# First attention of a four-stage transformer kernel: scores and maxima of two heads as pairs of 64-row matmuls

## The chip, the cores and the metric

The kernel runs on the 8 cores of one Trainium2 chip. Each core computes two of the 16 batch elements by itself; nothing is exchanged. The time is that of the slowest core, in microseconds (us), the median of several executions. A profile comes from one execution, traced on its slowest core, here core 1.

Each core has five engines with an instruction queue of their own: TensorE (PE; its weight loads are listed apart as PEld), VectorE (DVE), ScalarE (ACT), GpSimd (POOL) and SyncE (SP), which here only starts DMA transfers. An engine works through its own queue in order and waits for the others at semaphores.

## The reference

The whole is a tower of five stages on a [1024, 64] activation `h` per batch element: an embedding by a small Fourier transform, causal attention with 8 heads of 8 channels (the "first attention"), a mixture of 16 experts, attention with 4 heads of 16 channels, and a slice attention. The change is in the first attention:

```python
qkv = layernorm(h) @ w_qkv + b_qkv
q, k, v = split(qkv)                        # 8 heads of 8 channels
att = einsum('bhqd,bhkd->bhqk', q, k) / sqrt(8)
att = where(causal, att, -inf)              # a query sees itself and earlier keys
att = softmax(att, axis=-1)
h = h + (att @ v) @ w_proj + b_proj
```

## The kernel before

**Tiling.** All phases work in one program; `a0` and `a1` in the orders below are the first attention of batch elements 0 and 1, `m0`, `m1` the experts, `c0`, `c1` the second attention, `t` the embedding and `s` the last stage. Queries and keys are stored as three bf16 parts each, whose six products give the f32 product to enough digits; with 8 channels that makes 6 x 8 = 48 rows, and three further rows hold the (split) maximum of each query on the query side and ones on the key side, R = 51. So a matmul of 51 rows gives scores less their maxima.

**Storage.** `PACK = 2` heads share the 128 partitions of `qs`, one from partition 0, one from 64. In `ks` each head has a slot of its own with zeros in the other head's half, so that a matmul over all 128 rows picks its own head. Four memsets on GpSimd (L505, L506) clear both tensors at the start. Queries and keys of the first half of batch element 0 don't go through DRAM: TensorE spreads them with a selecting matmul (`expand`, L686), and ScalarE (L557, L561) and VectorE (L804, L808) evict them, keys in two halves. All others are stored into `stack` in DRAM (L457) and fetched from there (L401, L402).

**Steps.** A *unit* is 4 heads by 512 queries; there are 4 per batch element, 8 in all. Per unit:
- *maxima*: TensorE makes scores with queries on the output partitions (`maximum`, L599), adds the causal mask by a matmul of a mask with the identity where the block is on the diagonal (L602), and VectorE reduces each to a maximum (L747). The banks rotate over three (`plan.bank`), and the matmul waits for the reduction of the bank's last user (`max_done`). The first half of the queries takes 16 diagonal maxima of 128 to 512 columns a unit, the second half 16 more of 512 columns without mask.
- *parts and rows*: five short VectorE steps (L759 to L769), a transpose (L608), a ScalarE copy (L514) and a DMA (`send_rows`, L411) put the maxima into rows 48 to 50 of `qs`.
- *scores, exponentials, products*: for each block of 128 keys, TensorE makes the scores of 4 heads again, with keys on the output partitions (`score`, L647, mask L650), into three banks in rotation; ScalarE exponentiates them (L530); TensorE multiplies the four with the values (`products`, L628), as four 32-column tiles.
- *sec, divide*: the outputs are transposed (L722) and divided by the sum (L826, L833); later projected (L737).

**Order.** Each engine's sequence is written out by hand in a table (`TENSOR_ORDER`, `VECTOR_ORDER` and so on), where `a0.max.2.4` is the fifth maximum of batch element 0's third unit. Nothing else orders the work; before the change a `max` or `score` entry is one head.

## Time and profile before

| | us |
|---|---|
| median of 3 executions (465.25 to 466.48) | 465.46 |
| profiled execution | 465.97 |
| its span on core 1, the slowest | 464.2 |
| spans of the other seven cores | 456.9 to 463.3 |
| TensorE busy | 433.9 (93%) |
| VectorE busy | 317.7 (68%) |
| ScalarE busy | 250.3 (54%) |
| GpSimd busy | 92.8 (20%) |

The span goes from the first to the last instruction of the core; the execution's own time is 1.8 us longer. "Busy" counts a matmul from its start until its modelled end, about 0.17 us after its last column, so TensorE can be busy in a stretch and yet have short gaps between starts. A row of the grouped view reads: line, engine, operation, output<-inputs, shapes, count | busy time, mean ns of one | idle time of the engine just before them and what ended it. `64*128` means that a matmul uses 64 rows and 128 columns of the array.

### The profile page before, as it was taken

To read this page: it belongs to the slowest core of one execution; us is meant where nothing else is said; L and a number is where in the kernel's file an instruction comes from. 1 tells how busy PE (TensorE), PEld (TensorE's weight loads), DVE (VectorE), ACT (ScalarE), POOL (GpSimd) and SP (SyncE) were. 2 spreads that over 40 slices of the span, in tenths; PEclk is the share of its full clock that TensorE was granted. 3 is DMA by queue.
4 is the path that set the end of the run, shared out by engine and by line. 5 is a ranking of instruction groups with operands and counts; after the bars stand their busy time and mean duration, and the time that the engine had idled before them with its cause. 6 is when DMAs were issued, how large, how long until landed. Compare 5 with 4: busy or idle time off the path is not lost.

```text
span 464.2 us, 7518 instructions; the slowest of 8 cores (456.9 to 464.2 us)
## 1 busy us (share of the span) xinstructions
PE 433.9 (93%) x2754; PEld 180.0 (39%) x2754; DVE 317.7 (68%) x690; ACT 250.3 (54%) x531; POOL 92.8 (20%) x101
## 2 busy tenths in 40 slices
PE   8988989999999998999999799999999999979996
PEld 4644544554454433332233111323333322334653
DVE  4249899799898450762453867699699961968931
ACT  1351544757668886545355001497745779745621
POOL 9151441700002000200161000053000000452500
PEclk9998899999999999999999856999999999989999
DMA  7806820433001000000005400014600000000011
GB/s 225 278 13 127 210 84 2 113 95 68 4 1 40 2 1 2 0 1 0 0 2 124 153 1 0 1 39 121 199 12 3 0 2 0 2 0 1 2 24 23
DMA packets 18486, 22.96 MB, mean 49 GB/s; under 512 B 7219, under 2 KB 15195, under 8 KB 18194
## 3 DMA queue, kind: packets, MB, share of 16 engines
q1 hardware_dynamic: 18018, 21.31, 17.1%
q0 software_dynamic: 432, 1.18, 0.8%
q8 instruction: 22, 0.36, 0.3%
q14 instruction: 14, 0.11, 0.1%
HBM read 16.30 MB, written 6.13 MB: 48 GB/s over the span
## 4 chain that ended last, share of the span: by engine, by line
PE 76%; DVE 10%; ACT 5%; DMA 3%; issue 2%; POOL 1%; SPq 1%; ACTq 0%; DVEq 0%; POOLq 0%
PE banks L628 13%; PE banks L599 12%; PE banks L647 12%; DVE attn_mxp L747 7%; PE banks L1038 6%; PE banks L1044 6%; ACT attn_probs L530 3%; PE banks L221 2%; PE banks L1357 2%; PE banks L1343 2%; PE banks L1478 2%; PE banks L1459 2%; PE banks L1027 1%; PE banks L650 1%; DMA attn_ks<-attn_stack 1%
## 5 line engine op out<-in xcount | busy, mean ns | idle before, releaser
L747 DVE TENSOR_REDUCE attn_mxp<-banks 128x1 f32<-128x512 f32 (+3 forms) x320 | 175.5, 602 | 28.2 <-PE banks L599 17.1
L530 ACT ACTIVATE attn_probs<-banks 128x512 f32<-128x512 f32 (+3 forms) x320 | 149.1, 538 | 54.8 <-PE banks L628 29.5
L599 PE MATMUL banks<-attn_ks,attn_qs 99*128 99x512 bf16 (+4 forms) x320 | 105.1, 374 | 8.4 <-DVE attn_mxp L747 5.1
L647 PE MATMUL banks<-attn_qs,attn_ks 99*128 99x512 bf16 (+4 forms) x320 | 93.9, 352 | 3.1 <-ACT attn_probs L530 1.5
L628 PE MATMUL banks<-attn_probs,attn_v 128*32 128x512 f32 (+3 forms) x640 | 72.1, 538 | 0.3 <-ACT attn_probs L530 0.2
L971 ACT ACTIVATE moe_hs<-banks 128x512 f32<-128x512 f32 x64 | 35.1, 595 | 62.4 <-PE banks L1038 59.4
L599 PEld LDWEIGHTS banks<-attn_ks,attn_qs 128*128 128x128 bf16 (+1 forms) x320 | 30.3, 99 | 74.2 <-DVE attn_mxp L747 53.2
L647 PEld LDWEIGHTS banks<-attn_qs,attn_ks 128*128 128x128 bf16 (+1 forms) x320 | 29.5, 98 | 60.5 <-ACT attn_probs L530 42.9
L1135 DVE TENSOR_TENSOR moe_xg<-norm_xt,banks 128x512 f32<-128x512 f32 x32 | 21.9, 683 | 26.6 <-PE banks L1027 22.4
L1038 PE MATMUL banks<-moe_xg,moe_w 64*128 64x512 f32 x128 | 38.0, 671 | 1.6 <-ACT moe_hs L971 1.5
L75 POOL TENSOR_TENSOR norm_stat<-norm_stat,norm_mhalf 128x4 f32<-128x4 f32 x16 | 16.4, 1029 | 111.4 <-DVE norm_stat L63 111.4
L1044 PE MATMUL banks<-moe_hs,moe_w 128*64 128x512 f32 x128 | 34.8, 642 | 0.0
L602 PE MATMUL banks<-attn_mask,identb 128*128 128x128 bf16 x128 | 27.3, 229 | 0.0
L650 PE MATMUL banks<-attn_mask,identb 128*128 128x128 bf16 x128 | 26.2, 222 | 0.0
L1238 POOL TENSOR_TENSOR sl_wn<-sl_es,sl_rs 128x512 f32<-128x512 f32 x16 | 16.7, 1051 | 44.6 <-DVE sl_rs L1494 44.6
L628 PEld LDWEIGHTS banks<-attn_probs,attn_v 128*32 128x32 f32 x640 | 13.8, 108 | 25.0 <-issue 16.0
L75 POOL TENSOR_TENSOR moe_ystat<-moe_ystat,norm_mhalf 128x4 f32<-128x4 f32 x4 | 4.1, 1035 | 95.4 <-DVE moe_ystat L63 95.4
L1555 DVE TENSOR_REDUCE sl_mx<-banks 128x8 f32<-128x512 f32 x16 | 10.8, 677 | 14.1 <-PE banks L1478 14.0
L1281 ACT ACTIVATE sl_wt<-banks 128x512 f32<-128x512 f32 x16 | 9.5, 596 | 13.0 <-PE banks L1357 12.7
L1038 PEld LDWEIGHTS banks<-moe_xg,moe_w 64*128 64x128 f32 x128 | 10.2, 192 | 15.3 <-issue 12.0
L221 PE MATMUL banks<-tok_x,tok_mw 128*64 128x256 f32 x128 | 15.0, 388 | 0.0
L602 PEld LDWEIGHTS banks<-attn_mask,identb 128*128 128x128 bf16 x128 | 13.1, 102 | 1.7
(190 smaller groups left out, 484.7 us busy)
## 6 DMA issues: line engine op xcount, KB each, us to landing
tok_x<-tok_x_dram SPq DMA_DIRECT2D x4, 576.0 KB, 9.2
attn_stack<-attn_parts SPq DMA_DIRECT2D x11, 192.0 KB, 3.0
tok_x<-tok_x_dram SPq DMA_DIRECT2D x4, 512.0 KB, 10.1
moe_w<-moe_w_dram SPq DMA_DIRECT2D x2, 1024.0 KB, 8.7
attn_qs<-attn_stack SPq DMA_DIRECT2D x4, 396.0 KB
attn_ks<-attn_stack SPq DMA_DIRECT2D x4, 396.0 KB
attn_stack<-attn_parts SPq DMA_DIRECT2D x11, 128.0 KB, 2.9
attn_qs<-attn_stack SPq DMA_DIRECT2D x6, 192.0 KB, 4.2
```

The lines of the kernel that those rows point to most:

```text
L221: r = pe.matmul(quarters[64 * k:64 * k + 64, th, nh].rearrange("p n v -> p (n v)"), mw[:, k, j, :], xs[b][:, th, 8 * nh + k:8 * nh + k + 8 ...
L530: act_e.activation(probs[:, GH * slot + j, 0:w], scores_t[:, n % SCORES, 0:w], ACT.Exp, scale=SCALE).then_inc(exp_done, 1)
L599: r = pe.matmul(out[:, 0:w], qs[b][0:K, qt // QT, hh // PACK, P * (qt % QT):P * (qt % QT) + P], ks[b][0:K, kh, hh, 0:w], start=True, stop= ...
L602: r = pe.matmul(out[:, w - P:w], identb[:], mask[:, 0, :], start=False, stop=True)
L628: r = pe.matmul(out_t[32 * j:32 * j + 32, q0 - 512 * qh:512], vv[b][:, kt, h0 + j, :], probs[:, GH * slot + j, 0:w], start=(kt == 0), stop ...
L647: r = pe.matmul(into, ks[b][0:K, kt // 4, h0 + j, P * (kt % 4):P * (kt % 4) + P], qs[b][0:K, qh, (h0 + j) // PACK, q0 - 512 * qh:512], sta ...
L650: r = pe.matmul(into[:, 0:P], identb[:], mask[:, 1, :], start=False, stop=True)
L747: dve.tensor_reduce(mxp[:, k % 4, j, qt % QT, kh:kh + 1], banks[:, plan.bank[n], 0:w], AX.X, ALU.max)\
L971: a.activation(hs[:, n % HS, :], zb(n), ACT.Relu).then_inc(relu_done, 1)
L1038: pe.matmul(zb(2 * n + a), w1[side, arg, :], xg[side, n % XG, :], start=True, stop=True)\
L1044: r = pe.matmul(yb[side, :], w2[:, arg, :], hs[:, (2 * n + a) % HS, :], start=False, stop=(arg == E - 1), skip_group_check=True)
L1135: dve.tensor_tensor(xg[:, n % XG, :], norm.xt[b][:].rearrange("p t q -> p (t q)"), wb, ALU.mult)\
```

## The change

Two heads of the first attention become a pair of matmuls on 64 rows each, rows 0 to 63 and 64 to 127, for the maxima and for the scores. A `max` or `score` entry of the order is now one pair in this attention (`PACK = 2`) and still one head in the second (`PACK = 1`). The maxima use the 48 rows of products alone. The zeros in `ks` go, so `ks` has 4 slots instead of 8, key evictions of the expansion are whole and all on ScalarE, query evictions all on VectorE, and the four memsets go. The mask is added in two 64-row parts per head, with a half identity that is stored twice, once with its halves swapped, so that each head's two parts run on its own side. A pair's wait is that of its second member. All tables of order are new, those of the later stages too.

```diff
-            elif what == "consts":
-                for i in range(2):
-                    pool.memset(qs[i][:].bitcast(F32), 0.0).then_inc(s_zero, 1)
-                    pool.memset(ks[i][:].bitcast(F32), 0.0).then_inc(s_zero, 1)
...
                 side, t = expand_plan(arg)
+                act_e.wait_ge(ex_ready, arg + 1)
                 if side:
-                    act_e.wait_ge(s_pick, 32)
-                    act_e.wait_ge(s_zero, 4)
-                    act_e.wait_ge(ex_ready, arg + 1)
-                    act_e.activation(ks[0][0:C, 0, 2 * t], banks[0:C, EX_BANKS[arg % 3], :], ACT.Identity,
-                                     bias=ones3[0:C, 0:1]).then_inc(ex_act, 1)
-                elif t % 2 == 0:
-                    act_e.wait_ge(ex_ready, arg + 1)
+                    act_e.activation(ks[0][:, 0, t], banks[:, EX_BANKS[arg % 3], :], ACT.Identity,
+                                     bias=ones3[:, 0:1]).then_inc(ex_act, 1)
+                else:
                     act_e.activation(qs[0][:, 0, t], banks[:, EX_BANKS[arg % 3], :], ACT.Copy).then_inc(ex_act, 1)
...
-        def maximum(k, m):
-            n = plan.before[k] + m
-            out, before = banks[:, plan.bank[n], :], plan.bank_before[n]
-            if before is not None:
-                pe.wait_ge(max_done, before + 1)
...
-            r = pe.matmul(out[:, 0:w], qs[b][0:K, qt // QT, hh // PACK, P * (qt % QT):P * (qt % QT) + P],
-                          ks[b][0:K, kh, hh, 0:w], start=True, stop=not diag)
+        def maximum(k, i):
+            pair = range(PACK * i, PACK * i + PACK)
...
+            for m in pair:
+                n = plan.before[k] + m
+                outs.append(banks[:, plan.bank[n], :])
+                before = plan.bank_before[n]
+            if before is not None:
+                pe.wait_ge(max_done, before + 1)
+            fetched_rows(k, qt, kh)
+            D = 6 * hd
+            for a, m in enumerate(pair):
+                hh = h0 + maxima[k][m][2]
+                r = pe.matmul(outs[a][:, 0:w],
+                              qs[b][64 * a:64 * a + D, qt // QT, hh // PACK, P * (qt % QT):P * (qt % QT) + P],
+                              ks[b][64 * a:64 * a + D, kh, hh // PACK, 0:w], start=True, stop=not diag)
+                if not diag:
+                    r.then_inc(max_ready, 1)
             if diag:
-                r = pe.matmul(out[:, w - P:w], identb[:], mask[:, 0, :], start=False, stop=True)
-            r.then_inc(max_ready, 1)
+                for part in range(2):
+                    for a in range(PACK):
+                        side, low = slice(64 * a, 64 * a + 64), 64 * (part ^ a)
+                        r = pe.matmul(outs[a][:, w - P + low:w], half_ident[side, part], mask[side, part, 0, low:P],
+                                      start=False, stop=part == 1)
+                        if part:
+                            r.then_inc(max_ready, 1)
...
-            if n >= SCORES:
-                pe.wait_ge(exp_done, n + 1 - SCORES)
+            if n + PACK > SCORES:
+                pe.wait_ge(exp_done, n + PACK - SCORES)
+            for a in range(PACK):
+                rows, t = slice(64 * a, 64 * a + R), (h0 + j + a) // PACK
+                r = pe.matmul(scores_t[:, (n + a) % SCORES, 0:w], ks[b][rows, kt // 4, t, P * (kt % 4):P * (kt % 4) + P],
+                              qs[b][rows, qh, t, q0 - 512 * qh:512], start=True, stop=not diag)
...
-            attn["ks"] = [sb(f"attn_ks{i}", [P, 2, 8, T // 2], BF16, scope) for i in range(2)]
+            attn["ks"] = [sb(f"attn_ks{i}", [P, 2, 4, T // 2], BF16, scope) for i in range(2)]
...
 SYNC_ORDER = """
-t0.load t0.x.0-1 a0.loads.0-1 t0.ones t1.x.0 a0.loads.2 t1.x.1 a0.loads.3 a0.fill a0.stack.1 a0.fetch.1 a0.rows.0
+t0.load t0.x.0-1 t0.ones t1.x.0 a0.loads.0 a0.loads.3 t1.x.1 a0.loads.1-2 a0.stack.1 c0.loads a0.fill a0.fetch.1
```

Three places of the new order follow.

The first is TensorE in the masked part of batch element 1's third unit, around its maxima of 256 and 384 columns. `attn_ks,attn_qs` are matmuls for maxima, `attn_qs,attn_ks` those for scores. Before:

```order
L599 MATMUL banks<-attn_ks,attn_qs 128x384
L602 MATMUL banks<-attn_mask,identb 128x128
L647 MATMUL banks<-attn_qs,attn_ks 128x512
L650 MATMUL banks<-attn_mask,identb 128x128
L599 MATMUL banks<-attn_ks,attn_qs 128x384
L602 MATMUL banks<-attn_mask,identb 128x128
L599 MATMUL banks<-attn_ks,attn_qs 128x384
L602 MATMUL banks<-attn_mask,identb 128x128
L599 MATMUL banks<-attn_ks,attn_qs 128x512
```

And now:

```order
L595 MATMUL banks<-attn_ks,attn_qs 128x384 x2
L604 MATMUL banks<-attn_mask,attn_half_ident 128x128
L604 MATMUL banks<-attn_mask,attn_half_ident 128x64 x2
L604 MATMUL banks<-attn_mask,attn_half_ident 128x128
L653 MATMUL banks<-attn_qs,attn_ks 128x384 x2
L661 MATMUL banks<-attn_mask,attn_half_ident 128x64
L661 MATMUL banks<-attn_mask,attn_half_ident 128x128 x2
L661 MATMUL banks<-attn_mask,attn_half_ident 128x64
L595 MATMUL banks<-attn_ks,attn_qs 128x384 x2
L604 MATMUL banks<-attn_mask,attn_half_ident 128x128
L604 MATMUL banks<-attn_mask,attn_half_ident 128x64 x2
L604 MATMUL banks<-attn_mask,attn_half_ident 128x128
```

Each maximum or score with its one mask has become a pair with four shorter ones, and pairs of maxima and of scores take turns. In this set of 16 maxima, products and transposes stand between other pairs in the same way.

The second is SyncE's queue from the stores of the second half of batch element 0 on. Before:

```order
L457 DMA attn_stack<-attn_parts 64x512
L401 DMA attn_qs<-attn_stack 48x4x512
L402 DMA attn_ks<-attn_stack 48x4x512
L401 DMA attn_qs<-attn_stack 48x4x512
L402 DMA attn_ks<-attn_stack 48x4x512
L411 DMA attn_qs<-attn_mrows 3x8x128 x2
```

And now:

```order
L451 DMA attn_stack<-attn_parts 64x512
L414 DMA attn_wqk<-attn_wqk_dram 128x256
L414 DMA attn_bqk<-attn_bqk_dram 128x1
L414 DMA attn_wv<-attn_wv_dram 128x128
L414 DMA attn_bv<-attn_bv_dram 128x64
L414 DMA attn_wp<-attn_wp_dram 128x128
L414 DMA attn_bp<-attn_bp_dram 128x64
L417 DMA attn_stack<-attn_mfill_dram 2x12x512 x2
L425 DMA attn_ks<-attn_mfill_dram 3x4x512 x6
L398 DMA attn_qs<-attn_stack 48x4x512
L399 DMA attn_ks<-attn_stack 48x4x512
```

The second attention's eight loads (formerly ten, issued late in the first attention) and the six fills (formerly ahead of the stores) now stand between the stores and the fetch; the rows of maxima follow behind the fetch as before.

The third is TensorE in the experts of batch element 1, where the second attention begins (`ident,attn_xn` its transposes, `attn_xt,attn_wqk` its projection, the rest the experts). Before:

```order
L1038 MATMUL banks<-moe_xg,moe_w 128x512 x2
L1044 MATMUL banks<-moe_hs,moe_w 64x512 x4
L661 MATMUL banks<-ident,attn_xn 128x128 x2
L1027 MATMUL banks<-moe_gt,moe_sel 128x512
L669 MATMUL banks<-attn_xt,attn_wqk 128x256 x2
L1038 MATMUL banks<-moe_xg,moe_w 128x512 x2
```

And now:

```order
L1051 MATMUL banks<-moe_hs,moe_w 64x512 x4
L1045 MATMUL banks<-moe_xg,moe_w 128x512 x2
L674 MATMUL banks<-ident,attn_xn 128x128 x2
L1034 MATMUL banks<-moe_gt,moe_sel 128x512
L682 MATMUL banks<-attn_xt,attn_wqk 128x256 x2
```

The transposes now come behind two experts' second products instead of three.

## Rows read from the trace of the kernel before

**Rows 1.** The page, busy time, share of the span and instructions.
```profile
PE 433.9 (93%) x2754; PEld 180.0 (39%) x2754; DVE 317.7 (68%) x690; ACT 250.3 (54%) x531; POOL 92.8 (20%) x101
```

**Rows 2.** Stretches: length; PE, PEld, DVE, ACT, POOL busy; granted clock; DMA.
```profile
34.00:47.00 13.00, 11.10 (x76) 6.24 (x73) 12.50 (x33) 2.14 (x5) 2.31 (x3) 0.87 0.60 125
...
62.00:157.80 95.80, 94.92 (x775) 46.50 (x775) 84.39 (x200) 63.32 (x151) 16.42 (x18) 1.00 0.16 39
...
163.50:182.00 18.50, 17.34 (x145) 6.12 (x142) 6.15 (x26) 15.87 (x39) 0.00 (x0) 1.00 0.01 2
```

**Rows 3.** Who waited for whom, DVE, 62 to 158: us, times, longest.
```profile
DVE attn_mxp L747 <- PE banks L602: 7.6, 13, 2.2
DVE attn_mxp L747 <- PE banks L599: 2.4, 6, 0.6
```

**Rows 4.** Matmuls of 64 rows: timeline at 30 us; the page's group.
```profile
30.23 1.47 PE L686 MATMUL banks<-attn_parts,attn_pickq 64*128 64x512 bf16 x9
...
L1038 PE MATMUL banks<-moe_xg,moe_w 64*128 64x512 f32 x128 | 38.0, 671 | 1.6 <-ACT moe_hs L971 1.5
```

**Rows 5.** Timeline (start, length) of PE at 113 us.
```profile
113.01 0.59 PE L599 MATMUL banks<-attn_ks,attn_qs 128*128 128x512 bf16 x2
...
113.97 1.06 PE L628 MATMUL banks<-attn_probs,attn_v 128*32 128x512 f32 x8
```

**Rows 6.** Groups by shape, PE, 62 to 157.8 us.
```profile
L599 PE MATMUL banks<-attn_ks,attn_qs 128*128 128x512 bf16 x78 | 26.1, 381 | 0.3 <-DVE attn_mxp L747 0.2
L647 PE MATMUL banks<-attn_qs,attn_ks 128*128 128x512 bf16 x72 | 23.0, 380 | 0.8 <-DMA attn_qs<-attn_mrows 0.8
...
L599 PE MATMUL banks<-attn_ks,attn_qs 128*128 128x384 bf16 x24 | 7.3, 329 | 0.3 <-DVE attn_mxp L747 0.2
L647 PE MATMUL banks<-attn_qs,attn_ks 128*128 128x384 bf16 x20 | 5.9, 329 | 0.0
```

**Rows 7.** Timeline of PE at the first maximum.
```profile
33.76 0.22 PE L599 MATMUL banks<-attn_ks,attn_qs 128*128 128x128 bf16 x1 [0.88 <-DVE attn_qs L808]
33.82 0.22 PE L602 MATMUL banks<-attn_mask,identb 128*128 128x128 bf16 x1
```

**Rows 8.** Chain of waits (start, length) at the first maxima.
```profile
34.05 0.02 issue
34.07 0.30 DVE attn_mxp L747
34.38 0.05 issue
```

**Rows 9.** Timeline of DVE, reductions of four widths in the first unit.
```profile
34.07 0.69 DVE L747 TENSOR_REDUCE attn_mxp<-banks 128x1 f32<-128x128 f32 x3 [0.45 <-PE banks L602]
...
35.17 1.09 DVE L747 TENSOR_REDUCE attn_mxp<-banks 128x1 f32<-128x256 f32 x3
...
36.63 1.95 DVE L747 TENSOR_REDUCE attn_mxp<-banks 128x1 f32<-128x384 f32 x4
...
38.49 2.48 DVE L747 TENSOR_REDUCE attn_mxp<-banks 128x1 f32<-128x512 f32 x4
```

**Rows 10.** Second attention, first maxima: chain of waits; timeline of PE.
```profile
258.09 4.88 DVE attn_mxp L747 x8
...
263.02 1.21 PE L599 MATMUL banks<-attn_ks,attn_qs 99*128 99x512 bf16 x2 [0.21 <-DVE attn_mxp L747]
...
268.60 1.21 PE L599 MATMUL banks<-attn_ks,attn_qs 99*128 99x512 bf16 x2 [0.19 <-DVE attn_mxp L747]
```

**Rows 11.** Timeline: the last memset; the key expansion's evictions on DVE.
```profile
8.40 3.52 POOL L506 MEMSET attn_ks<- 128x4096 f32 x1
...
31.18 1.43 DVE L804 TENSOR_SCALAR attn_ks<-banks,attn_ones 64x512 bf16<-64x512 f32 x2 [1.87 <-PE banks L686]
```

**Rows 12.** Timeline of SyncE's DMA queue.
```profile
32.77 1.99 SPq L457 DMA_DIRECT2D attn_stack<-attn_parts  x3
...
43.47 1.61 SPq L411 DMA_DIRECT2D attn_qs<-attn_mrows  x2
```

## What it will do to the time

> **What bounds the kernel now.** I read the page first, then the table of stretches, then who waits for whom inside the first attention, and last single instructions.
>
> The page shows TensorE busy through 93% of the span [rows 1], so whatever takes work from TensorE looks promising. The first attention runs from about 34 us (first maximum) to about 182 us (last exponential), and cut there the stretches say more [rows 2]. From 62 to 157.8 us, where the maxima end, TensorE is busy in 94.9 of 95.8 us, but VectorE in 84.4 too, ScalarE in 63.3. TensorE ends most waits, with VectorE only 11 us behind it. The waits agree: there the maxima's reductions (L747) sat idle 7.6 + 2.4 = 10.0 us for TensorE [rows 3]. From 163.5 to 182 us ScalarE is busy in 15.9 of 18.5 us: the exponentials of the last four heads, which can't start before their maxima are known, set the end. So the chain is: last maximum (157.8), its row through ScalarE and a DMA (until 163.5), 18.5 us of exponentials, then the mixture of experts. A gain must come from an earlier last maximum or a shorter tail.
>
> **Scores and maxima on half the rows.** Before, each matmul of L599 and L647 of this attention uses 128 rows, half of the keys' being zeros. Now two heads run on 64 rows each. Do two such tiles run together? At 30.23 us nine bf16 matmuls of 64 rows and 512 columns took 1.47 us from first start to last end [rows 4]. One after the other, at the 0.21 us from start to start of full-height ones (two in 0.59 us [rows 5], one lasting 0.38 [rows 6]), they need 8 x 0.21 + 0.38 = 2.1 us. They alternate sides except at the end, so sides overlap. The experts' f32 matmuls of 64 rows do so too: 128 of 0.671 us, 86 us together, occupy 38.0 us [rows 4]. A full pair thus costs 0.22 us for 0.43. From 62 to 157.8 us there are 78 + 72 full maxima and scores, and 24 + 20 of 384 columns, as many of 256 and of 128 [rows 6]: 150 x 0.213 + 44 x (0.16 + 0.107 + 0.053) = 46 us, of which half goes, 23 us of TensorE's time. The mask matmuls start 0.055 us apart (33.82 after 33.76 [rows 7]); a pair had two (0.11 us) and now has four, two per side, again about 0.11: nothing gained. The products of probabilities and values (L628, 1.06 us for four heads [rows 5]) are unchanged. TensorE falls from 95 to about 72 us there, so VectorE becomes the bound.
>
> **The most this can give.** With VectorE never idle, the last maximum comes 10.0 us sooner [rows 3]; its reductions keep their number and widths. The Trainium skill, "TensorEngine Tiling (Array Packing)", section PSUM Bottleneck, says the same in general: tiling makes TensorE faster but not the emptying of PSUM, which may then limit. By that rule the saving ends at VectorE's 84.4 us and not at TensorE's 72; the trace agrees.
>
> **What the pairs cost: a shallower buffer.** The maxima rotate over three banks. Before, matmul n needed reduction n-3 to be over, and two more reductions covered it. A pair n, n+1 needs reduction n-2, the first of the pair before, and only the second one covers it. Is one enough? From a reduction's end to TensorE's start is 0.05 us (34.37 to 34.42 [rows 8]); from a matmul's end to the reduction 0.02 (34.05 to 34.07 [rows 8]). Reductions follow each other every 0.205, 0.335, 0.465 and 0.60 us at 128, 256, 384 and 512 columns (three in 0.69, three in 1.09, four in 1.95, four in 2.48, less the last one's 0.28 to 0.68) [rows 9], overlapping by 0.08.
> - Without mask: 0.05 + 0.38 + 0.02 = 0.45 us, covered by 0.52. No loss, 0.07 to spare. The second attention shows just this: with two banks, eight reductions from 258.09 take 4.88 us, 0.61 each [rows 10].
> - With mask: 0.05 + 0.055, 0.11, 0.16 or 0.21 for the score + 0.055 for the first mask + 0.22 for the second + 0.02 = 0.40, 0.45, 0.51, 0.56, covered by 0.125, 0.255, 0.385, 0.52. A loss of 0.27, 0.20, 0.12 and 0.04 a pair; two pairs of each make 1.3 us for the 16 masked maxima of a unit.
>
> A unit is four heads by half the queries; each of the 8 has 16 masked maxima, four of them 16 full ones as well. TensorE must moreover put products (1.06 us) between pairs, which just fits the 1.2 us of a full pair, but not a narrower one or one that holds a pair of scores besides. VectorE's other work between maxima hides some. I stepped through the second batch element's third unit in the new order with these durations: its 8 full pairs lose 0.35 us, its 8 masked ones 1.1. After 62 us come four full and six masked sets: 4 x 0.35 + 6 x 1.1 = 8.0 us of new idle time for the 10.0 that go. Gain 2.0 us. Bounds: a gain of 10.0 if other work covers all; a loss of 4 if six masked sets lose 1.3 and each of 33 products (132 scores of [rows 6], four to a product) costs 0.2: 7.8 + 6.6 = 14.4.
>
> **The tail.** Scores rotate over three banks too, so ScalarE gets the same shallower buffer. It idles 18.5 - 15.9 = 2.6 us there now [rows 2]. Products compete less, narrow pairs lose. I take a gain of 0.5; bounds +2.5 and -1.
>
> **The opening.** The key expansion's evictions go from eight of 64 rows to four of 128, all on ScalarE, and the queries' four all go to VectorE: there four of 0.76 us and two casts become four casts, about 1.7 us less (two of the first in 1.43 us [rows 11]). GpSimd's memsets end at 11.9 us and their first user is that eviction at 31.18 [rows 11]: taking them away gives nothing. Against the 1.7 stand 2 x 1.3 us of masked pairs in the first two units, where VectorE is almost always busy (12.50 of 13.00 us [rows 2]). SyncE now issues the second attention's eight loads (about 0.5 us each) and the six fills between the stack's stores, done at 34.8, and the fetch; the first row of maxima left at 43.47 [rows 12]. The queue would be free for it at about 45 us, and the row, behind VectorE's work, is ready at about 47: covered. If not, TensorE stands at the first score with maxima queued behind it. And the clock: it was already granted at half for a part of this stretch (0.87 on average [rows 2]), and less work on TensorE makes that likelier. A full pair's cycle is then 1.39 us for 1.20 (five pairs start from 263.02 to 268.60 [rows 10]). 1.7 - 2.6 is a loss of 0.9; I take 1.0. Bounds 1 gain, 4 loss.
>
> **The rest.** The experts and both later stages keep their instructions, in another order. The second attention's first reduction is at 258.09 [rows 10], behind a chain of projections and DMAs; its transposes now come one expert's second product sooner (about 1.2 us, if it takes what the first ones take: 38.0 us for 32 [rows 4]), and one fewer expert stands ahead of the maxima on VectorE. I take 1.0 us gained; bounds 3 gained, 2 lost, since a new order can open a wait.
>
> **Sum**, against the profiled execution, 465.97 us with a span of 464.2: 2.0 + 0.5 - 1.0 + 1.0 = 2.5 us less, 463.5. The median before, 465.46, is 0.5 under the profiled one: 463.0 us, 0.5% faster.
>
> **The rivals.**
> 1. Faster: the covers work everywhere. All of it gives 10.0 + 0.5 - 1.0 + 1.0 = 10.5 us, 455 us; with half of the 8.0 covered, 459. For it: VectorE runs 50 other instructions from 62 to 157.8 us (200 less 150 [rows 2, 6]), and the new order spreads them. Against: six of these stood in the masked set that I stepped through, and it lost 1.1 all the same. Chance 0.2.
> 2. Slower: the shallow buffer costs more than the idle time it replaces. Each product meets a masked cycle or one with scores, the 4 us from above are lost, and the opening loses 1 to 3: 466 to 471 us, about 468. It decides once new idle time after 62 us passes 10 us, 2 us a unit. For it: TensorE still has 72 us of work in some 86, strictly in turn. Chance 0.2.
> 3. Slower, by the clock: TensorE's work thins, and half the clock is granted over long stretches of the first attention. 10 us at half then do the work of 5: each such stretch costs up to 5 us, 468 to 473. Against: in the tail, where TensorE waits for ScalarE, the clock was 1.00 (2.4 GHz) [rows 2]; it fell where TensorE did one full matmul per 0.6 us [rows 10]. Chance 0.07.
> 4. The change doesn't do what it says: the two sides run in turn. TensorE keeps its 95 us and loses cover: about 470 us. [Rows 4] speak against it. Chance 0.03.
>
> **How the numbers follow.** The forecast, 460.5 to 465.5, has 0.5. A measurement tells about 0.3%, 1.4 us, from no change. Of the 0.5, 0.3 lie below 464.1 and 0.2 within; the first rival adds 0.2 to faster (0.49 rounded down for its edge), the others 0.3 to slower, less 0.05 for mild cases that end within. Faster 0.49, same 0.25, slower 0.26. For 8 in 10 the range takes in most of rivals 1 and 2: 456.5 to 470.
>
> **What would show it.** In the changed profile: matmuls of 48 and 51 rows starting in pairs; the last maximum at about 156 us; 8 us of idle time ahead of the reductions after 62 us, most of it before those of 128 and 256 columns; the last exponential near 179.5 us; 3 to 7 us at half clock before 60 us; the second attention's first reduction at about 255.5 us. A last maximum near 150 us is the first rival's, after 159 the second's; a clock below 1.00 between 62 and 180 us the third's. The forecast is wrong, too, if the stages after 182 us change by more than 3 us.

## The result, and the profile after

The changed kernel takes 474.33 us (median of five runs, 472.88 to 495.81); the kernel before, run on the same chip, 465.46. The ratio is 1.0167, 95% interval [1.0135, 1.0199]: about 8 us slower, where 2.5 us faster was forecast and 470 was the end of the range. (Some runs of both kernels are lengthened by a lower clock on one die; ratios leave them out, so medians and ratios of one kernel need not agree.)

The page of the changed kernel, busy time and two rows of the 40 slices (11.8 us each), then the clock row of the kernel before:

```profile
PE 421.4 (89%) x3010; PEld 170.0 (36%) x3010; DVE 320.4 (68%) x688; ACT 252.4 (53%) x529; POOL 81.8 (17%) x97
...
PE   8986788888989887999998979998999999879996
...
PEclk9995555999999999999999866998999999988999
```

```profile
PEclk9998899999999999999999856999999999989999
```

TensorE's busy time did fall, from 433.9 us [rows 1], although its matmuls ran at half clock in slices 4 to 7. Before, those slices held two short falls. The stretches of [rows 2], now on core 5, and one more to the last maximum (length; PE, PEld, DVE, ACT, POOL busy; granted clock; DMA share; GB/s):

```profile
34.00:47.00 13.00, 9.04 (x56) 4.53 (x55) 9.86 (x27) 1.68 (x3) 0.02 (x1) 0.58 0.55 130
62.00:157.80 95.80, 83.73 (x942) 36.03 (x942) 83.21 (x194) 62.22 (x149) 16.44 (x17) 0.90 0.19 48
163.50:182.00 18.50, 15.24 (x151) 5.95 (x149) 8.84 (x33) 15.48 (x37) 0.00 (x0) 1.00 0.01 2
...
85.00:165.10 80.10, 70.26 (x824) 29.80 (x826) 71.35 (x165) 59.11 (x134) 13.78 (x15) 1.00 0.18 42
```

Two things stand out. From 34 to 47 us VectorE, busy in 12.50 of 13.00 us before [rows 2], is busy in 9.86: the opening is no longer VectorE's. And the clock is 0.58 there. The stretch from 36 to 80 us on two cores of the changed kernel and on one of the kernel before:

```profile
core 0: us, PE busy (x) PEld busy (x) DVE busy (x) ACT busy (x) POOL busy (x), PEclk, DMA share, GB/s
36.00:80.00 44.00, 33.27 (x315) 14.15 (x310) 34.74 (x83) 15.37 (x39) 10.67 (x15) 0.66 0.37 105
...
core 5: us, PE busy (x) PEld busy (x) DVE busy (x) ACT busy (x) POOL busy (x), PEclk, DMA share, GB/s
36.00:80.00 44.00, 35.00 (x264) 14.53 (x266) 31.66 (x75) 13.71 (x33) 10.64 (x15) 0.50 0.39 105
```

```profile
core 5: us, PE busy (x) PEld busy (x) DVE busy (x) ACT busy (x) POOL busy (x), PEclk, DMA share, GB/s
36.00:80.00 44.00, 39.92 (x291) 19.32 (x290) 42.18 (x100) 17.93 (x47) 12.63 (x17) 0.96 0.38 110
```

VectorE did 75 instructions in the time in which it did 100. Its waits say for whom. Changed kernel, 31 to 85 us, then 85 us to its last maximum; and the kernel before, 34 to 76 us, then to its last maximum (engine, line waited for: us in total, times, longest):

```profile
DVE attn_mxp L761 <- PE banks L604: 9.0, 18, 1.4
DVE attn_mxp L761 <- PE banks L595: 3.4, 5, 1.0
DVE attn_qs L815 <- PE banks L699: 1.8, 2, 0.9
...
DVE attn_mxp L761 <- PE banks L604: 5.9, 17, 1.1
DVE attn_mxp L761 <- PE banks L595: 0.8, 3, 0.4
```

```profile
DVE attn_mxp L747 <- PE banks L602: 0.5, 1, 0.5
DVE attn_qs L808 <- PE banks L686: 0.3, 1, 0.3
DVE attn_mxp L747 <- PE banks L599: 0.2, 1, 0.2
...
DVE attn_mxp L747 <- PE banks L602: 7.6, 13, 2.2
DVE attn_mxp L747 <- PE banks L599: 1.9, 5, 0.6
```

Late, at full clock, the waits fell from 9.5 to 6.7 us, as meant. Early they grew from 1.0 to 14.2 us. How it begins, PE and DVE of core 5 (start, length, instruction, idle before and its releaser):

```profile
32.48 0.23 PE L595 MATMUL banks<-attn_ks,attn_qs 48*128 48x128 bf16 x2 [0.38 <-DVE attn_mxp L761]
32.55 0.25 PE L604 MATMUL banks<-attn_mask,attn_half_ident 64*128 64x128 bf16 x4
33.18 0.28 PE L595 MATMUL banks<-attn_ks,attn_qs 48*128 48x256 bf16 x2 [0.38 <-DVE attn_mxp L761]
...
35.41 0.34 PE L595 MATMUL banks<-attn_ks,attn_qs 48*128 48x384 bf16 x2 [0.52 <-DVE attn_mxp L761]
...
36.48 0.50 PE L595 MATMUL banks<-attn_ks,attn_qs 48*128 48x384 bf16 x2 [0.65 <-DVE attn_mxp L761]
```

```profile
32.83 0.49 DVE L761 TENSOR_REDUCE attn_mxp<-banks 128x1 f32<-128x128 f32 x2 [0.21 <-PE banks L604]
33.59 0.75 DVE L761 TENSOR_REDUCE attn_mxp<-banks 128x1 f32<-128x256 f32 x2 [0.26 <-PE banks L604]
...
35.86 1.02 DVE L761 TENSOR_REDUCE attn_mxp<-banks 128x1 f32<-128x384 f32 x2 [0.18 <-PE banks L604]
37.17 1.02 DVE L761 TENSOR_REDUCE attn_mxp<-banks 128x1 f32<-128x384 f32 x2 [0.29 <-PE banks L604]
```

The two engines take turns: a pair, then two reductions, then a pair. TensorE idles 0.4 to 0.65 us ahead of each pair shown, VectorE 0.2 to 0.3. At 36.1 us on this core the clock falls to 1.2 GHz and stays there for 44.4 us. In the kernel before it fell on this core at 36.1 us too, but was back at 39.5; in its profiled execution every core has such a short fall, from 33 to 37 us on or from 47, cores 1 and 6 have a second, at 48 and 60 us, and each time the clock is back. So the fall itself is not new; what is new is that it lasts. Core 5 of the kernel before, then of the changed kernel:

```profile
35.00:40.00 5.00, 4.79 (x28) 2.29 (x28) 4.99 (x14) 0.00 (x0) 2.07 (x3) 0.66 0.59 152
40.00:45.00 5.00, 4.83 (x36) 3.28 (x36) 4.68 (x14) 1.03 (x3) 0.00 (x0) 1.00 0.87 157
```

```profile
35.00:40.00 5.00, 3.30 (x25) 2.29 (x26) 4.01 (x9) 0.00 (x0) 0.00 (x0) 0.61 0.45 119
40.00:45.00 5.00, 3.62 (x19) 1.42 (x19) 3.78 (x12) 0.69 (x1) 0.00 (x0) 0.50 0.57 131
```

At half clock the same eight products take 1.93 us for 1.07:

```profile
57.66 1.93 PE L632 MATMUL banks<-attn_probs,attn_v 128*32 128x512 f32 x8
...
124.73 1.07 PE L632 MATMUL banks<-attn_probs,attn_v 128*32 128x512 f32 x8
```

**The ledger.** This table gives, for each kernel's profiled execution, the mean over the eight cores: the first maximum's reduction, then the time from there to the start of the 17th, from that to the 33rd, and so on, to the end of the 192nd and last, to the last exponential, to the second attention's first maximum, and to the end; the mean span; the time at a clock below full in the first 200 us; and the ratio with its interval. All times in us, from the traces.

```
kernel            first  ->17  ->33  ->65  ->97 ->192  ->exp  ->2nd  ->end   span   low  ratio
before             33.9  12.8   8.5  18.8  21.3  61.5   23.5   76.7  203.1  460.1   5.1
after              32.6  15.4  10.2  25.7  20.5  60.3   24.3   75.2  204.7  468.9  41.8  1.0167 [1.0135, 1.0199]
before_pairwait    33.9  18.4  10.4  19.8  24.1  69.0   23.4   76.9  202.9  478.8  20.1  1.0406 [1.0365, 1.0446]
before_48rows      33.9  19.8  16.4  22.9  25.2  74.8   23.9   77.0  205.6  499.5  45.2  1.0815 [1.0742, 1.0887]
orders_as_before   33.7  18.5  14.7  25.9  25.0  72.7   31.3   77.0  203.4  502.2  72.1  1.1053 [1.1011, 1.1095]
rest_as_before     32.7  15.5  10.2  25.5  20.6  60.2   24.5   80.8  204.2  474.3  42.3  1.0364 [1.0333, 1.0396]
single_waits       32.9  13.9   8.8  25.9  21.0  60.1   24.2   75.2  204.1  466.1  41.0  1.0134 [1.0052, 1.0216]
warm_open*         32.9  13.5   9.6  26.3  20.9  60.2   24.4   75.2  205.5  468.5  26.7  1.0128 [1.0031, 1.0225]
warm_more          32.8  13.6  11.1  22.7  22.8  60.4   25.0   75.4  203.4  467.2   6.0  1.0211 [1.0120, 1.0302]
warm_scores        32.8  13.5   9.8  22.9  22.4  60.7   24.6   75.2  204.4  466.4   9.8  1.0172 [1.0122, 1.0223]
single_warm_rest   32.8  12.6  10.8  23.9  22.4  59.9   24.4   81.0  203.7  471.4  20.1  1.0253 [1.0209, 1.0298]
warm_lean          32.8  13.6  10.9  22.5  22.1  60.2   24.5   75.2  203.8  465.6   6.4  1.0176 [1.0127, 1.0224]
single_open        32.8  13.3   9.3  23.3  21.3  59.8   24.2   75.2  203.1  462.1  14.5  1.0086 [1.0052, 1.0120]
single_k2          33.1  13.3   9.3  22.6  21.9  60.7   24.4   75.1  203.7  464.0   9.0  1.0113 [1.0069, 1.0156]
single_lean        33.0  13.3   9.6  21.3  20.8  59.8   24.2   75.2  201.7  458.9   1.3  1.0039 [1.0010, 1.0068]
single_lean_c      32.9  13.3   9.6  22.0  20.7  59.8   24.2   75.2  202.9  460.5   3.0  1.0023 [1.0002, 1.0044]
before_c_dup       33.5  12.8   8.7  18.5  21.3  61.5   23.5   77.0  202.9  459.7   4.7  1.0004 [0.9983, 1.0025]
* without cores 2 and 3, whose granted clock was 0.81 or 0.50 from 22 to 182 us
```

After against before: 1.3 us won up to the first maximum, 2.6 + 1.7 lost to the 33rd, 6.9 lost to the 65th, 0.8 + 1.2 won to the last, 0.8 lost in the tail, 1.5 won and 1.6 lost behind it. The sum is 8.8 us; all of it arises between 33 and 85 us. What stands behind the second attention's first maximum varies with the execution: in the changed kernel it took 202.7 us on core 1 and 207.3 on core 5, which had the clock at half for 1 and 10 us of its last 150.

One execution stands for each kernel in this table. Over all the executions that the ratios rest on, the mean span of the cores is 459.8 us before, 468.9 for the changed kernel, 465.3 for single_waits, 465.5 for warm_lean, 462.5 for single_open and 461.3 for single_lean. The row of single_lean is the fastest of its eight executions (458.9; the others 460.8 to 462.4).

### The profile page after: what moved, and what is told of

Its sections match the earlier page's. It is cut to its first block, busy times and chain, and to the rows that moved or that the text cites. A ratio compares the mean times of both kernels' runs of the same rounds, so it can differ in the third digit from the quotient of the medians.

```text
span 471.7 us, 8010 instructions; the slowest of 8 cores (465.8 to 471.7 us)
## 1 busy us (share of the span) xinstructions
PE 421.4 (89%) x3010; PEld 170.0 (36%) x3010; DVE 320.4 (68%) x688; ACT 252.4 (53%) x529; POOL 81.8 (17%) x97
## 4 chain that ended last, share of the span: by engine, by line
PE 75%; DVE 11%; ACT 8%; issue 3%; DMA 1%; POOL 0%; SPq 0%; ACTq 0%; DVEq 0%
PE banks L632 14%; PE banks L595 11%; PE banks L653 9%; DVE attn_mxp L761 9%; PE banks L1045 7%; PE banks L1051 7%; ACT attn_probs L519 4%; PE banks L221 2%; PE banks L1364 2%; PE banks L1485 2%; PE banks L1350 2%; PE banks L682 2%; PE banks L1034 2%; PE banks L1466 2%; PE banks L604 1%
## 5 line engine op out<-in xcount | busy, mean ns | idle before, releaser
L761 DVE TENSOR_REDUCE attn_mxp<-banks 128x1 f32<-128x512 f32 (+3 forms) x320 | 178.3, 603 | 32.9 <-PE banks L604 14.9
L519 ACT ACTIVATE attn_probs<-banks 128x512 f32<-128x512 f32 (+3 forms) x320 | 151.8, 535 | 61.1 <-PE banks L661 31.7
L595 PE MATMUL banks<-attn_ks,attn_qs 96*128 96x512 bf16 (+4 forms) x320 | 86.1, 399 | 19.6 <-DVE attn_mxp L761 17.7
L653 PE MATMUL banks<-attn_qs,attn_ks 99*128 99x512 bf16 (+4 forms) x320 | 75.3, 369 | 10.6 <-ACT attn_probs L519 9.6
L632 PE MATMUL banks<-attn_probs,attn_v 128*32 128x512 f32 (+3 forms) x640 | 76.8, 560 | 0.1
L595 PEld LDWEIGHTS banks<-attn_ks,attn_qs 48*128 48x128 bf16 (+1 forms) x320 | 22.2, 98 | 78.0 <-DVE attn_mxp L761 66.0
L653 PEld LDWEIGHTS banks<-attn_qs,attn_ks 51*128 51x128 bf16 (+1 forms) x320 | 21.4, 97 | 63.7 <-ACT attn_probs L519 54.8
L604 PE MATMUL banks<-attn_mask,attn_half_ident 64*128 64x128 bf16 (+1 forms) x256 | 18.1, 224 | 0.0
L661 PE MATMUL banks<-attn_mask,attn_half_ident 64*128 64x64 bf16 (+1 forms) x256 | 17.6, 218 | 0.0
L661 PEld LDWEIGHTS banks<-attn_mask,attn_half_ident 64*128 64x128 bf16 x256 | 13.3, 105 | 5.8 <-issue 2.4
```

Of the source, the lines that this page charges most:

```text
L519: act_e.activation(probs[:, GH * slot + j, 0:w], scores_t[:, n % SCORES, 0:w], ACT.Exp, scale=SCALE).then_inc(exp_done, 1)
L595: r = pe.matmul(outs[a][:, 0:w], qs[b][64 * a:64 * a + D, qt // QT, hh // PACK, P * (qt % QT):P * (qt % QT) + P], ks[b][64 * a:64 * a + D, ...
L604: r = pe.matmul(outs[a][:, w - P + low:w], half_ident[side, part], mask[side, part, 0, low:P], start=False, stop=part == 1)
L632: r = pe.matmul(out_t[32 * j:32 * j + 32, q0 - 512 * qh:512], vv[b][:, kt, h0 + j, :], probs[:, GH * slot + j, 0:w], start=(kt == 0), stop ...
L653: r = pe.matmul(scores_t[:, (n + a) % SCORES, 0:w], ks[b][rows, kt // 4, t, P * (kt % 4):P * (kt % 4) + P], qs[b][rows, qh, t, q0 - 512 * ...
L661: r = pe.matmul(scores_t[:, (n + a) % SCORES, 0:high], half_ident[side, part], mask[side, part, 1, 0:high], start=False, stop=part == 1)
```

## The experiments

**Is it the clock?** Two theories: A, the clock falls because TensorE has too little to do, and that costs the time; B, the pairs' waits cost it and the clock is a symptom. The first run gives TensorE work to do while it waits.

```diff
+            if causal and (k, i) < (1, 5):
+                if (k, i) == (0, 0):
+                    pe.wait_ge(*banks_free[0])
+                for _ in range(2):
+                    pe.matmul(banks[:, 0, :], identb[:], mask[:].rearrange("p a b q -> p (a b q)"), start=True, stop=True)
```

> The changed kernel with two 128-row, 512-column products of the mask table into an unused bank behind each of the first 13 pairs of maxima (all of unit 0, pairs 0 to 4 of unit 1). Their results are not read. Theory A (the half clock from 36 us on costs the time, and it falls because TensorE has too little to do between 31 and 48 us): the granted clock stays at 1.00 through most of 36 to 80 us, the 64th maximum ends near 76 to 78 us in place of 80 to 84, and the kernel takes 466 to 469 us against 474.3. Theory B (the pairs' shallow buffer costs the time, the clock is a symptom): each pair waits 0.4 us more behind the added products, and the kernel takes 474 to 478 us. A third outcome, the clock falls all the same some microseconds later, gives 472 to 475 us and says that units 1 to 3 are too thin as well.

The third outcome. The clock held until 47 to 56 us, and the first 32 maxima took 2.5 us less than in the changed kernel; then it fell for 20 to 27 us, and the next 32 took 26.3 us. On three of the six cores it had also been at half from 47 to 50 us, among the last added products, so these hold the clock for the most part and only where they stand. Next, pairs are multiplied once more ahead of the real ones, too:

```diff
+            if causal and 1 <= k < 4:
+                for a, m in enumerate(pair):
+                    hh = h0 + maxima[k][m][2]
+                    pe.matmul(outs[a][:, 0:w],
+                              qs[b][64 * a:64 * a + D, qt // QT, hh // PACK, P * (qt % QT):P * (qt % QT) + P],
+                              ks[b][64 * a:64 * a + D, kh, hh // PACK, 0:w], start=True, stop=True)
```

> The kernel warm_open, and in units 1 to 3 each pair of maxima is multiplied twice, the second time over the first (same values). Theory A: if the clock falls in warm_open behind 48 us, it stays at 1.00 here to 80 us and the kernel takes 466 to 470 us, no more than 2 us over warm_open if the clock held there too. Theory B: TensorE's added 4 to 8 us delay the pairs, and it is slower than the changed kernel, 476 to 480 us.

On core 5 the clock was 1.00 from 36 to 80 us, against the changed kernel's 0.50:

```profile
36.00:80.00 44.00, 34.91 (x402) 15.73 (x403) 37.77 (x90) 16.47 (x42) 10.66 (x15) 1.00 0.37 105
```

The 33rd to the 65th maximum took 22.7 us in place of 25.7, but the doubled products delay the pairs (22.8 us to the 97th for 20.5), and the time did not fall: ratio 1.0211, 1.7 us less on the mean core. A alone is not enough.

**Is it the wait for two banks?** Each head of a pair waits for its own bank (and a masked head's products are issued together, so that two masked heads no longer lie side by side, which gives TensorE some more to do):

```diff
-            if before is not None:
-                pe.wait_ge(max_done, before + 1)
             for a, m in enumerate(pair):
+                before = plan.bank_before[plan.before[k] + m]
+                if before is not None:
+                    pe.wait_ge(max_done, before + 1)
```

> The changed kernel, in which each head of a pair of maxima waits for its own bank and issues its product and mask parts before the other's: the buffer is as deep as in the kernel before, but the two heads of a masked pair no longer lie side by side. Theory B (shallow buffer): VectorE's 0.2 to 0.6 us idle ahead of each pair between 32 and 58 us goes, the 32nd maximum ends 2 to 3 us sooner, and the kernel takes 468 to 471 us. Theory A: what it does to the clock decides. If TensorE's longer busy time holds the clock, as B but to 466 us; if the clock stays at half from 36 us to over 66 us, it takes 472 to 475 us.

The first 32 maxima took 22.7 us in place of 25.6: that much is the wait's (with the order of the mask products, which changed too). But the clock was low for 41 us as in the changed kernel, so the long fall needs no pairwise wait, and the 33rd to the 65th took 25.9. In all 2.8 us on the mean core in the table, 3.6 over all executions; the ratio's interval takes in the changed kernel's.

**Both at once.** warm_lean keeps the pairs' waits and doubles maxima only where it needs to; single_lean has the single waits too.

```diff
-            if causal and 1 <= k < 4:
+            if causal and (1 <= k < 3 or (k == 3 and i < 4)):
```

> The changed kernel with two products of the mask table behind each of the first 13 pairs and with the maxima's pairs doubled only in units 1 and 2 and the first 4 pairs of unit 3 (warm_more doubled all of units 1 to 3). Theory A: the clock stays at 1.00 up to 80 us but for short falls, the 64th maximum ends at 75 to 80 us, and from there to the 96th it takes the 20.5 us of the changed kernel in place of warm_more's 22.8: 466 to 469 us. If more than half of the cores fall to half clock for over 10 us between 50 and 80 us, 470 to 474 us.

> The kernel warm_lean with each head of a pair of maxima waiting for its own bank. Theory A with a share for the buffer: unit 0 and 1 end 1 to 2 us sooner than in warm_lean, 464 to 468 us. Rival: only the clock counts, as warm_lean within 1 us.

Alone, the held clock missed: warm_lean was expected at 466 to 469 us, and took 473.9 in the median although its clock was low for 6.4 us only. With single waits and the clock held the ratio falls from 1.0167 to 1.0039. The four kernels (changed, single_waits, warm_lean, single_lean) are the four cells of one table. Over all executions the mean core gains 3.6 us by single waits, 3.4 by the held clock and 7.6 by both, which is the sum within what executions differ by; it then needs 1.5 us more than in the kernel before. By the slowest core neither remedy alone gives anything that the ratios can tell from noise, and both together give 1.3%. Whether the two causes feed each other, beyond adding up, is not shown. The waits of VectorE from 36 to 80 us, core 5 of single_lean:

```profile
DVE attn_mxp L769 <- PE banks L607: 5.1, 11, 1.2
DVE attn_mxp L769 <- PE banks L599: 0.7, 3, 0.4
```

They are 5.8 us, against 11.1 on the first two lines of the same stretch in the changed kernel; on the same core they are 6.0 in single_waits and 6.6 in warm_lean, so either remedy takes away nearly half of them.

Two smaller doses: single_open has no doubled maximum, single_k2 doubles only unit 2's.

> The kernel single_lean without any doubled maximum: single waits, and two products of the mask table behind each of the first 13 pairs. If the opening decides, the clock holds to 80 us and, with nothing doubled, it is 1 to 3 us faster than single_lean, 463 to 466 us. If units 2 and 3 are too thin as well, the clock falls near 50 to 60 us on most cores for 15 to 30 us and it takes 469 to 473 us.

> The kernel single_lean with the doubled maxima of unit 2 alone (unit 1 and the start of unit 3 are single). If unit 2 is where the clock is decided, it holds as in single_lean, the 64th maximum comes up to 1 us sooner, and the time is 0 to 2 us less, 464 to 467 us. Otherwise one or more cores fall to half clock for 10 us and more, and it takes 468 to 472 us.

single_open: 14.5 us at low clock, 462.1 us, ratio 1.0086; a middling dose with a middling result. Its cores answer a question that the kernels leave open, since they run the same instructions at different clocks. Core 6 and core 7 from 57 to 81 us:

```profile
57.00:81.00 24.00, 20.04 (x225) 9.80 (x225) 22.78 (x53) 14.14 (x37) 8.50 (x8) 1.00 0.21 66
...
57.00:81.00 24.00, 21.11 (x180) 9.28 (x180) 16.25 (x39) 8.55 (x24) 5.95 (x5) 0.51 0.28 92
```

From the 33rd to the 65th maximum cores 2 and 6, at full clock all the time, took 19.4 and 19.7 us, near the 18.8 of the kernel before; core 7, at half for 23.5 us, took 27.3. That is about 3.3 us for 10 at half clock. In the changed kernel core 0 was at half for 8.1 us of this stretch and took 22.4, core 2 for 26.6 and took 27.2: 2.6 us for 10. With 19.9 us at half there in the mean, an estimate of the clock's part in the 6.9 us lost between these maxima is 5.2 to 6.6 us.

single_k2 came out no better than single_open, though its clock was low for less time: it gained 0.7 us to the 65th maximum and lost 1.5 from there to the last, where on cores 1, 3 and 7 the clock was at half for 7 us from about 100 us on and the last 96 maxima took 62.2 us for 59.7. Why it fell there is open. The other way of holding it, score pairs doubled in the first 14 steps (`causal and g < 14`) beside the products of warm_open, missed:

> The kernel warm_open (two products of the mask table behind each of the first 13 pairs), and here the score pairs of the first 14 steps are multiplied twice (same values) in place of the maxima, so that TensorE's added work stands where it would wait for VectorE. Theory A: the clock holds at 1.00 from 36 to over 80 us as in warm_more, and the added work delays the maxima less than the 22 us that warm_more took from the 32nd to the 64th: 19 to 20 us, and the kernel takes 467 to 470 us. Rival: the clock falls again behind 55 us (as in warm_open), 472 to 475 us; or the clock holds and the stretch still takes 22 us, then the loss is not the clock's but the pairs' waits.

Four cores held the clock at full from 52 to 80 us and took 20.2 to 20.6 us from the 33rd to the 65th; two lost it for 17 us at 65 us and took 27.6, and the slowest core sets the time. The same with single waits, one product in place of two, and the old orders behind the first attention:

> All that is suspected taken out at once: each head of a pair of maxima waits for its own bank (single_waits), one product of the mask table behind each of the first 13 pairs and score pairs doubled in the first 14 steps (to hold the clock), and the rest in the order of the kernel before. Theory A with the rest's order: 459 to 464 us, below the kernel before. If the clock is not held: 466 to 470 us. If only the waits or only the rest count, 468 to 472 us.

It failed (ratio 1.0253): one product behind each pair left the clock low for 10 us and more from 40 to 48 us on in seven cores, and from the last exponential to the second attention it took 5.8 us more than the changed kernel, as rest_as_before below.

**What the wait costs by itself.** In the kernel before, only the wait is made that of a pair:

```diff
             out, before = banks[:, plan.bank[n], :], plan.bank_before[n]
+            if causal and m % 2 == 0:
+                before = plan.bank_before[n + 1]
```

> The kernel before, in which the first of every two maxima of the first attention waits for the banks of both, as a pair does; products, orders and everything else stay. If the shallow buffer alone were the loss: 471 to 475 us. Theory A (the wait matters most through TensorE's idle time, which the 128-row products of this kernel fill): VectorE waits 0.1 to 0.3 us more per two maxima in the first 32, the clock falls for 3 to 10 us more than before, and it takes 466 to 470 us. If the wait costs nothing where products are long: 464 to 466 us.

All three expectations were too low: 18.7 us, ratio 1.0406. The wait lowers the clock as well, with the products as long as before: 20.1 us at half in the mean for 5.1, on every core from 33 to 37 us on, for 10 to 24 us. But the cost is not confined to the low clock: from the 65th maximum to the last, at full clock, it takes 93.1 us for 82.8. Its TensorE at 94 us:

```profile
92.31 0.59 PE L601 MATMUL banks<-attn_ks,attn_qs 128*128 128x512 bf16 x2
92.74 0.59 PE L649 MATMUL banks<-attn_qs,attn_ks 128*128 128x512 bf16 x2
94.13 0.39 PE L601 MATMUL banks<-attn_ks,attn_qs 128*128 128x512 bf16 x1 [0.79 <-DVE attn_mxp L749]
```

Two maxima, two scores, then the next two maxima must wait until both banks are free: TensorE stands for 0.79 us, and the score and the products behind them with it. So the order matters, and the next run has the changed kernel's instructions in the old ones (each pair at its second head's place).

> The changed kernel's instructions in the order of the kernel before on all engines: each pair stands where its second head stood; evictions and clearing that no longer exist are left out. If the change's own orders are what thins TensorE's work between 31 and 60 us, the clock stays at 1.00 here and the time is 462 to 468 us. If the pairs as such do it (half the product time in the same stretch of VectorE's reductions), the clock falls near 36 us on all cores as in the changed kernel, and the time is 470 to 476 us.

Far outside both expectations: ratio 1.1053, 502.2 us on the mean core, 72.1 us of the first 200 at low clock, and 97.7 us from the 65th maximum to the last at mostly full clock. The pairs, their waits and the old order together cost 42 us; the new orders take back 33. So the new orders did not bring the half clock: it comes with the pairs and their waits in either order, on all cores, and lasts longer in the old one.

**The rest's order.** Old orders only behind the first attention:

> The changed kernel in which, on every engine, what stands behind the last step of the first attention has the order of the kernel before (experts, second attention, last layer). Theory A (order of the rest costs 2 to 3 us of the loss): from the first gathered product to the first maximum of the second attention the time does not grow, but the 17 expert steps in it take 37.8 us as before in place of 41.7, and the kernel is 2 to 4 us faster than the changed one, 470 to 472 us, with the half clock between 36 and 80 us as before in the changed one. Rival (the rest's order costs nothing, all is lost ahead of it): 474 us, within 1 us of the changed kernel.

The expectation fell: 5.4 us slower than the changed kernel on the mean core, all of it between the last exponential and the second attention (80.8 us for 75.2). The new order there is 1.5 us better than the old one was in its own kernel. My reading, which no run shows, is that the seam between two orders made for different pasts costs more than either.

**Rows without pairs.** In the kernel before, the maxima read 48 rows in place of 128, nothing else:

```diff
+            rows = slice(64 * (hh % PACK), 64 * (hh % PACK) + 6 * hd)
-            r = pe.matmul(out[:, 0:w], qs[b][0:K, ...], ks[b][0:K, kh, hh, 0:w], ...)
+            r = pe.matmul(out[:, 0:w], qs[b][rows, ...], ks[b][rows, kh, hh, 0:w], ...)
```

> The kernel before, in which only the maxima's products are changed: they read the 48 rows of their own head in place of 128 rows of which 64 are zeros in the keys; masks, scores, waits and all orders stay. Two heads' products may then lie side by side where both have been issued. If the clock follows how long TensorE streams (theory A), it streams nearly as long as before up to 60 us, the clock stays at 1.00 but for one or two short falls, and the time is that of the kernel before or 1 to 3 us less, 462 to 466 us. If it follows how many rows are fed, it falls to 0.50 for tens of us near 36 us as in the changed kernel, and the time is 470 to 476 us. Theory B, that only the pairs' waits cost, gives 462 to 466 us too, whatever the clock.

All expectations were too low: it took 39 us more. A piece of its TensorE with no wait in it:

```profile
99.74 0.39 PE L648 MATMUL banks<-attn_qs,attn_ks 128*128 128x512 bf16 x1
100.06 0.39 PE L600 MATMUL banks<-attn_ks,attn_qs 48*128 48x512 bf16 x2
100.38 0.61 PE L648 MATMUL banks<-attn_qs,attn_ks 128*128 128x512 bf16 x2
...
103.74 0.23 PE L600 MATMUL banks<-attn_ks,attn_qs 48*128 48x128 bf16 x1
103.90 0.23 PE L603 MATMUL banks<-attn_mask,identb 128*128 128x128 bf16 x1
104.06 0.23 PE L600 MATMUL banks<-attn_ks,attn_qs 48*128 48x128 bf16 x1
```

A 512-column matmul of one shape follows its like after 0.21 to 0.22 us, but one of another height after 0.32 (99.74 to 100.06); the mask follows its 128-column maximum after 0.16 us, where it was 0.06 [rows 7]. Each change of tile height costs 0.10 us of TensorE, and this kernel changes up to twice per maximum: by an estimate 192 x 0.2 = 38 us of TensorE's time, if none of it were hidden. The clock was at half for 45.2 us of the first 200 besides, so the 39 us are not the changes' alone. The Trainium skill, "TensorEngine Tiling (Array Packing)", section Key Properties, says that changing the tiling mode drains TensorE. The trace agrees in that the next matmul starts 0.10 us late. The changed kernel escapes most of it, since scores, maxima and both masks now run on the same 64-row tiles, and its trace shows no such step between them. What it has left, from the masks to the products, the kernel before had too: there the first product started 0.149 us after a mask for the usual 0.056 (a change of width, `128*128` to `128*32`), here 0.117 for 0.028. The run doesn't settle what the clock follows, since these changes themselves keep TensorE from its work.

**Is a half clock always a loss?** The second attention's maxima come singly, TensorE waits 0.2 us again and again [rows 10], and the clock is at half for 10 to 14 us in the kernel before (24 on core 1), 17 to 21 in the changed one.

Each maximum of that attention's first unit is multiplied once more, ahead of the real one (`not causal and k == 0`), in the kernel before and in single_lean:

> The kernel before, with only the maxima of the second attention's first unit multiplied twice (same values). There the clock is at half for 10 to 14 us from 260 us on, while TensorE waits 0.2 us for VectorE ahead of each maximum. Theory A (too little work between waits lowers the clock, and the fall costs time): the clock holds, the maxima come every 0.60 us in place of 0.70, the expert products in the stretch run at full clock, and the kernel takes 461 to 464 us, 2 to 3 us less than before. Rival: no gain, or 1 to 3 us slower, since the doubled product delays each maximum.

> The kernel single_lean, and the maxima of the second attention's first unit are multiplied twice too, so that the clock may hold where it is at half for 17 us from 270 us on. Theory A: that stretch takes 2 to 4 us less, 461 to 466 us. Rival: the doubled products are no longer hidden behind the reductions (0.2 us of TensorE idle ahead of each), and it is 1 to 3 us slower than single_lean.

The clock held on every core (1.00 from 260 to 275 us on core 0, where it was 0.50 from 262 to 275 before):

```profile
260.00:275.00 15.00, 13.70 (x51) 3.21 (x50) 12.63 (x20) 1.60 (x4) 0.00 (x0) 1.00 0.06 24
```

And nothing was gained: ratio 1.0004 [0.9983, 1.0025], and 1.0023 for 1.0039 in the other pair. From this attention's first maximum to its 33rd the mean core took 25.0 us for 25.5. The two runs can't tell whether the half clock costs nothing there or the doubled products take what the held clock gives. No version of this study beat the kernel before.

## Why the prediction was wrong

- **TensorE's saving: right.** The pairs start side by side (two L595 in 0.39 us where two full-height ones took 0.59). The busy time shows only part of it: from the 65th maximum to the last TensorE is busy in 70.9 of 80.8 us on core 5, before in 82.8 of 82.8, since each short wait hides in the 0.17 us behind a last column. Without these, by an estimate from all its starts and lengths there, its columns take 55 us for 77, some 22 less; forecast were 23 for a stretch of 95.8.
- **The opening: the step that failed.** It was put at 1.0 us lost, bounds 1 gained and 4 lost, and as over before 62 us. To the 33rd maximum, at 55 us before, the loss is 3.0 us; at the 43rd, which came at 62 us before, it is 5.3, past the bounds. The step said that an opening bound by VectorE loses only what one reduction fails to cover, and that TensorE's clock would be low for 3 to 7 us. In fact the same idle time that I priced for VectorE (0.27 and 0.20 us forecast for the first two widths, 0.21 and 0.26 measured) leaves TensorE idle 0.4 to 0.65 us per pair. The clock fell there on all eight cores and stayed low for 31 to 48 us. At half clock neither engine was busy throughout (on core 5, 35.0 and 31.7 us of 44.0), and each waited for the other in a stretch where VectorE had been busy almost all the time. The sum had no term for a half clock beyond that, though it went on for another 4 to 24 us past 62.
- **The full-clock stretch: right where the clock was full, and wrong as forecast.** Forecast from 62 us to the last maximum: 2.0 us gained, 8.0 us of idle time. Measured from the 43rd maximum on: 2.5 us lost, 4.6 of them lost to the 65th, at half clock for the most part, and 2.1 gained from there. That the last comes so near the forecast 2.0 is in part luck, since it is earned on 82.8 us in place of 95.8. Behind the 65th VectorE's waits are 6.7 us, of which 5.9 before masked pairs and 0.8 before unmasked ones, as worked out. Single waits change nothing there (60.1 for 60.3 from the 97th on): the new order covers them.
- **The third rival, given 0.07, is what happened**, and its time, 468 to 473, was near the 474.3 measured. Its evidence against was read wrongly. That the clock was 1.00 in the tail (15.2 us of TensorE's work in 18.5 now, still at 1.00) says nothing of a place where pairs and reductions take turns; [rows 10] showed that very pattern with a half clock, and the pairs bring it to the opening. Its price of up to 5 us for 10 was too high: cores that run the same kernel at different clocks show 2.6 to 3.3 us for 10 (changed kernel and single_open, 33rd to 65th maximum).
- **The second rival's mechanism was real but not where I put it.** In the old order the pairwise wait costs 18.7 us (before_pairwait); in the new order it costs the first 32 maxima 2.9 us, and 4.2 us of the mean span once the clock is held by added work (461.3 for 465.5).
- **The tail**: 0.5 gained forecast, 0.8 lost measured, inside the bounds. **The rest**: 1.0 gained forecast; 1.5 gained to the second attention, 1.6 lost behind it, in a column in which kernels with the same instructions differ by up to 3.0 us (201.7 and 204.7).
- What is not shown: how much of the 8.8 us is the clock and how much the wait. Taking away one, the other or both gave 3.6, 3.4 and 7.6 us, but the added products cost time of their own. Nor is it shown which of TensorE's waits keeps the clock down, since pairs with single waits (single_waits) and single matmuls with the pairs' wait (before_pairwait) each lowered it.

## What to carry to other kernels

Before making TensorE's work shorter, look for stretches in which it already waits for another engine, and read the granted clock in the nearest stretch that has the pattern that you are about to create; a saving there bought nothing here, and the clock was lost for the work around it. When two producers are tied into one, count how many finished consumers the tied wait needs, in the opening as well as in the steady state, and expect the order of the work around it to need making anew: here the old order would have cost 33 us more. Judge by the slowest core, since a fall that strikes two cores of eight is a fall of the kernel.

## What was not expected of the hardware

- A change of tile height between two matmuls cost 0.10 us at full clock (0.32 us from start to start for 0.22, and 0.16 for 0.06 at 128 columns); up to two per maximum, with a longer half clock, made the kernel before 39 us slower.
- The clock can be held by products that nobody reads: two of 512 columns per pair (0.54 us from the first one's start to what follows, with the change of tile height) moved the fall from 36 us to 47 us and later. The long falls, of 20 to 27 us, began behind the last of them; the short one at 47 us, on three cores, among them.
- The Trainium skill, "TensorE: Matmul & The Clock Gate", section "A second HAM failure mode: psum-queue depth-cycling", describes TensorE idling a little between groups as it cycles through PSUM banks, and the clock going back and forth. The trace shows such idle time (0.4 to 0.65 us per pair) ahead of the fall, but in the changed kernel the half clock didn't alternate: it stayed for 30.7 to 47.8 us. Runs that filled the idle time moved or shortened it (warm_open, warm_more).
- Holding the clock at full in the second attention, where it had been at half for 14 us in the mean, by doubling its first unit's maxima gained nothing: ratio 1.0004.
